# GroupNorm sums moved one channel on, corner taps in threes, weight maximum across partitions by TensorE, in a three-stage convolution and LSTM kernel

**Profiler page.** The page is one execution under the profiler, slowest core; times in us unless marked ns, Lnnn a source line. Parts: engine busy times, 40 slices in busy tenths (PEclk is TensorE's granted clock), DMA queues, the critical chain, the costliest instruction groups (busy, mean ns, idle before and its releaser), DMA issues.

```text
span 2190.6 us, 51073 instructions
## 1 busy us (share of the span) xinstructions
PE 1821.8 (83%) x20315; PEld 1349.6 (62%) x20315; DVE 1803.6 (82%) x5255; ACT 1160.6 (53%) x2377; POOL 287.0 (13%) x385
## 2 busy tenths in 40 slices
PE   6988977999365455378999999999999999999874
PEld 3433433444111111278999888998899888899763
DVE  4888775887597797678888999999999999888874
ACT  2666555676200000266766666666666666676653
POOL 3333324343011111000000000000000000000000
PEclk9999988999787788579999999999999999999985
DMA  7756663663578987765473344332333333425345
GB/s 296 279 218 240 234 245 145 243 262 129 195 276 331 341 305 281 192 119 100 92 125 73 71 87 95 83 73 51 65 71 68 66 78 67 94 55 98 63 77 109
DMA packets 214476, 333.68 MB, mean 152 GB/s; under 512 B 133728, under 2 KB 170848, under 8 KB 208096
## 3 DMA queue, kind: packets, MB, share of 16 engines
q1 hardware_dynamic: 195616, 238.44, 33.2%
q0 software_dynamic: 16896, 66.85, 16.8%
q10 hardware_dynamic: 1728, 25.17, 2.7%
HBM read 187.63 MB, written 133.96 MB: 147 GB/s over the span
## 4 chain that ended last, share of the span: by engine, by line
DVE 40%; PE 9%; ACT 7%; issue 3%; POOL 0%; DVEq 0%; ACTq 0%
PE gates_ps L939 8%; DVE kept L1047 7%; ACT tanh_c L1024 6%; DVE h_rows L1079 6%; DVE cell L1065 6%; DVE h_split L1092 5%; DVE h_split L1083 5%; DVE kept_sum L1052 4%; DVE new L1058 4%; DVE hsum L1102 3%; ACT gates L1013 1%; PE gates_ps L946 1%; POOL h_rows L908 0%; DVE h_rows L1034 0%; ACT cand L1016 0%
## 5 line engine op out<-in xcount | busy, mean ns | idle before, releaser
L939 PE MATMUL gates_ps<-x_split,gate_w_split 128*128 128x26 f16 (+48 forms) x7350 | 525.2, 222 | 3.9 <-issue 3.9
L939 PE MATMUL gates_ps<-h_split,gate_w_split 128*128 128x28 f16 (+46 forms) x7422 | 445.8, 210 | 64.6 <-DVE h_split L1083 58.4
L236 PE MATMUL conv_ps<-x_in,toep 128*128 128x512 f32 x1024 | 468.8, 613 | 21.1 <-POOL x_in L211 21.1
L939 PEld LDWEIGHTS gates_ps<-x_split,gate_w_split 128*128 128x128 f16 x7350 | 458.5, 98 | 11.3 <-issue 5.8
L939 PEld LDWEIGHTS gates_ps<-h_split,gate_w_split 128*128 128x128 f16 x7422 | 374.3, 98 | 90.2 <-DVE h_split L1083 79.3
L1024 ACT ACTIVATE tanh_c<-cell 128x36 f32<-128x36 f32 (+31 forms) x490 | 155.0, 316 | 410.0 <-DVE cell L1065 407.3
L1013 ACT ACTIVATE gates<-gates_ps,ps_scale 128x144 f32<-128x144 f32 (+31 forms) x490 | 339.5, 693 | 53.7 <-PE gates_ps L939 48.5
L236 PEld LDWEIGHTS conv_ps<-x_in,toep 128*128 128x128 f32 x1024 | 194.3, 195 | 247.8 <-issue 226.1
L571 PE MATMUL y_ps<-h_in,w_plain 128*128 128x512 f32 x256 | 169.3, 770 | 129.2 <-POOL h_in L600 62.8
L263 ACT ACTIVATE gate<-conv_ps 64x1024 f32<-64x1024 f32 x128 | 130.3, 1018 | 221.5 <-PE conv_ps L236 220.4
L939 PE MATMUL gates_ps<-hsum,gate_w_split 128*128 128x154 f16 (+60 forms) x2169 | 219.4, 245 | 28.1 <-DVE hsum L1102 22.9
(11 more groups left out here) (102 smaller groups left out, 1949.5 us busy)
## 6 DMA issues: line engine op xcount, KB each, us to landing
x_in<-x_tiles SPq DMA_DIRECT2D x32, 2312.0 KB, 8.7
out<-h_rows POOLq DMA_DIRECT2D x31, 2048.0 KB, 14.3
conv_scratch<-soft SPq DMA_DIRECT2D x32, 1024.0 KB, 6.1
h_in<-conv_scratch SPq DMA_DIRECT2D x64, 512.0 KB, 3.7
xr_in<-x_res SPq DMA_DIRECT2D x64, 512.0 KB, 4.5
toep<-toeplitz SPq DMA_DIRECT2D x32, 512.0 KB, 10.0
out<-skewed ACTq DMA_DIRECT2D x8, 2048.0 KB, 18.3
out<-skewed_last ACTq DMA_DIRECT2D x4, 2048.0 KB, 18.2
```

The costliest lines, as they stand in the source:

```text
L236: mm = pe.matmul(conv_ps[m % CONV_RING][:, bb * TILES:(bb + 2) * TILES], toep[g % SLOTS][:, c, right, :], rhs, start=(right == 0), stop=(r ...
L939: return pe.matmul(gate_ps[g], w_split[:, w_half, part, GATES.index(g), :], rhs, start=start, stop=stop, skip_group_check=True)
```

**Timings so far.**

| what | value |
|---|---|
| median of 3 runs | 2195.84 us (2195.38 to 2196.39) |
| profiled execution, its own time | 2192.38 us |
| its span in the profile | 2190.6 us |
| TensorE matmul busy in the span | 1821.8 us (83%) |
| VectorE busy | 1803.6 us (82%) |
| ScalarE busy | 1160.6 us (53%) |
| GpSimd busy | 287.0 us (13%) |
| granted TensorE clock, mean | 0.921 |

**Task.**

```python
def _gn(v, G=32, eps=1e-5):
    g = v.reshape(B_, H_, W_, G, C_ // G)
    m = jnp.mean(g, axis=(1, 2, 4), keepdims=True)
    s = jnp.var(g, axis=(1, 2, 4), keepdims=True)
    return ((g - m) / jnp.sqrt(s + eps)).reshape(v.shape)
...
    gate_A = jax.nn.sigmoid(ifft_real(gA_f[None] * x_f))     # circular 7x7 depthwise convolutions
    gate_B = jax.nn.sigmoid(ifft_real(gB_f[None] * x_f))
    a_t = a_spatial * gate_A        # a_spatial: the 7x7 kernel itself, so non-zero in a corner only
    b_t = b_spatial * gate_B
    # T = 8 steps of h = sigmoid(-a_t) * h + sigmoid(a_t) * softplus(b_t), in log space
    return h_final @ W_out + b_out
...
    x = x + _L0_conv_ref(_gn(x), ..., 8)
    x = x + _L1_conv_ref(_gn(x), ...)      # gates: x @ w + b + h @ u, five gates of 128 x 128 weights
```

**Patch.** In stage 1, TensorE's sum of means for the group after next moves from behind the third channel to behind the fourth, and the sum of squares from behind the fourth channel to behind the first channel of the next group. On VectorE the steps that make the partial squares move from before the third product to behind it. The 49 taps are made three at a time in groups 1 to 17 (one in the last), where they were seven at a time in every second group from 3 to 15. The weight maximum starts in group 19 where it was group 17, and goes over the partitions by a matmul of ones with a diagonal matrix and a VectorE maximum over its 128 columns, instead of GpSimd's all-reduce; a 128x128 identity is loaded for that.

```diff
@@ -61,8 +61,9 @@
 SLOTS = 4
 CONV_RING = 3
 STAT_AHEAD = 2
-TAP_GROUPS = (3, 5, 7, 9, 11, 13, 15)
-W_MAX_GROUP = 17
+TAPS_A_GROUP = 3
+TAP_GROUPS = range(1, 2 + K * K // TAPS_A_GROUP)
+W_MAX_GROUP = 19
 
 
 def hold(engine, sem, value, held):
@@ -88,7 +89,7 @@
     }
 
 
-def stage1(nc, keep, x_tiles, toeplitz, corner_x, corner_kernels, lstm_w, lstm_b, lstm_b_row, conv_out, stats_out):
+def stage1(nc, keep, x_tiles, toeplitz, corner_x, corner_kernels, identity, lstm_w, lstm_b, lstm_b_row, conv_out, stats_out):
 
 
 
@@ -117,6 +118,8 @@
         w = sb("gate_w", [P, 2 * NG * P])
         w_abs = sb("gate_w_abs", [P, 2 * NG * P])
         w_max = sb("w_max", [P, 4])
+        eye = sb("eye", [P, P])
+        max_diag = sb("max_diag", [P, P])
         w_scale = sb("w_scale", [P, 1])
         bias_row = sb("gate_bias_row", [P, NSIG * P])
         bias_rest = sb("gate_bias_rest", [P, 2, NSIG * P])
@@ -125,6 +128,7 @@
         conv_ps = [ctx.enter_context(nc.psum_tensor(f"conv_ps{r}", [P, B * TILES], F32)) for r in range(CONV_RING)]
         mean_ps = ctx.enter_context(nc.psum_tensor("mean_ps", [P, 512], F32))
         ssq_ps = ctx.enter_context(nc.psum_tensor("ssq_ps", [P, 512], F32))
+        wmax_ps = mean_ps[:, 2 * P:3 * P]
 
         x_loaded = [sem(f"x_loaded{s}") for s in range(SLOTS)]
         toep_loaded = [sem(f"toep_loaded{s}") for s in range(SLOTS)]
@@ -154,6 +158,7 @@
         prepared = sem("prepared")
         w_part_max = sem("w_part_max")
         w_all_max = sem("w_all_max")
+        w_max_read = sem("w_max_read")
 
         block = ctx.enter_context(nc.Block())
 
@@ -181,6 +186,7 @@
                 load(g)
             sp.dma_start(w[:], lstm_w).then_inc(w_loaded, 16)
             sp.dma_start(keep["bias"][:], lstm_b).then_inc(w_loaded, 16)
+            sp.dma_start(eye[:], identity).then_inc(w_loaded, 16)
             sp.dma_start(bias_row[:], lstm_b_row.partition_broadcast(P)).then_inc(w_loaded, 16)
             for g in range(G):
                 if g + SLOTS < G:
@@ -211,10 +217,6 @@
                     op = pool.tensor_scalar(xs, xs, shift_scale[s][:, 0, b:b + 1], shift_scale[s][:, 1, b:b + 1],
                                             ALU.add, ALU.mult)
                 op.then_inc(normed, 1)
-                if g == W_MAX_GROUP:
-                    hold(pool, w_part_max, 1, held)
-                    pool.partition_all_reduce(w_max[:, 1:2], w_max[:, 0:1], P, bass.bass_isa.ReduceOp.max
-                                              ).then_inc(w_all_max, 1)
 
         @block.tensor
         def _(pe):
@@ -237,6 +239,11 @@
                                        toep[g % SLOTS][:, c, right, :], rhs, start=(right == 0), stop=(right == 1))
                 mm.then_inc(conv_done, 1)
 
+            def spread_weight_max():
+
+                pe.wait_ge(w_part_max, 1)
+                pe.matmul(wmax_ps, all_ones[:], max_diag[:], start=True, stop=True).then_inc(w_all_max, 1)
+
             pe.wait_ge(ones_set, 1)
             for g in range(STAT_AHEAD):
                 sum_of_means(g)
@@ -245,13 +252,17 @@
                 pe.wait_ge(normed, g + 1)
                 pe.wait_ge(toep_loaded[g % SLOTS], 16 * (g // SLOTS + 1))
                 channel(g, 0)
+                if STAT_AHEAD <= g + 1 < G:
+                    sum_of_squares(g + 1)
                 channel(g, 1)
                 channel(g, 2)
+                channel(g, 3)
+                if g == W_MAX_GROUP + 1:
+                    spread_weight_max()
+                if g == W_MAX_GROUP + 4:
+                    pe.wait_ge(w_max_read, 1)
                 if g + STAT_AHEAD < G:
                     sum_of_means(g + STAT_AHEAD)
-                channel(g, 3)
-                if g + STAT_AHEAD < G:
-                    sum_of_squares(g + STAT_AHEAD)
 
         @block.scalar
         def _(act):
@@ -348,31 +359,35 @@
                 op.then_inc(prepared, 1)
                 dve.wait_ge(prepared, chained[0])
 
-            def corner_taps(p):
+            def corner_taps(turn):
 
                 acc = keep["corner_conv"]
-                if p == 0:
+                if turn == 0:
                     dve.wait_ge(corner_loaded, 32)
                     dve.tensor_reduce(keep["tap_sum"][:], keep["kernels"][:, 1, :], mybir.AxisListType.X, ALU.add)
-                for q in range(K):
+                for k in range(turn * TAPS_A_GROUP, min((turn + 1) * TAPS_A_GROUP, K * K)):
+                    p, q = divmod(k, K)
                     src = corner[:, K - 1 - p:2 * K - 1 - p, (K - 1 - q) * B:(2 * K - 1 - q) * B]
-                    tap = keep["kernels"][:, 1, p * K + q:p * K + q + 1]
-                    if p == q == 0:
+                    tap = keep["kernels"][:, 1, k:k + 1]
+                    if k == 0:
                         chain(dve.tensor_scalar(acc[:], src, tap, None, ALU.mult))
                     else:
                         chain(dve.scalar_tensor_tensor(out=acc[:], in0=src, scalar=tap, in1=acc[:],
                                                        op0=ALU.mult, op1=ALU.add))
 
             def largest_weights():
-                dve.wait_ge(w_loaded, 48)
+                dve.wait_ge(w_loaded, 64)
                 chain(dve.tensor_scalar(w_abs[:].bitcast(I32), w[:].bitcast(I32), 0x7FFFFFFF, None, ALU.bitwise_and))
-                dve.tensor_reduce(w_max[:, 0:1], w_abs[:], mybir.AxisListType.X, ALU.max).then_inc(w_part_max, 1)
+                chain(dve.tensor_reduce(w_max[:, 0:1], w_abs[:], mybir.AxisListType.X, ALU.max))
+                dve.tensor_scalar(max_diag[:], eye[:], w_max[:, 0:1], None, ALU.mult).then_inc(w_part_max, 1)
                 dve.memset(keep["w_bias"][:], 0.0)
 
             def weight_scale():
 
                 dve.wait_ge(w_all_max, 1)
-
+                op = dve.tensor_reduce(w_max[:, 1:2], wmax_ps, mybir.AxisListType.X, ALU.max)
+                op.then_inc(w_max_read, 1)
+                dve.wait_ge(w_max_read, 1)
                 chain(dve.tensor_scalar(w_max[:, 2:3], w_max[:, 1:2], TINY, None, ALU.max))
                 chain(dve.tensor_scalar(w_max[:, 3:4].bitcast(I32), w_max[:, 2:3].bitcast(I32), EXPONENT, None,
                                         ALU.bitwise_and))
@@ -423,9 +438,9 @@
                     part_means(g + STAT_AHEAD)
                 multiply(g, 1)
                 extra(g)
+                multiply(g, 2)
                 if g + STAT_AHEAD < G:
                     part_squares(g + STAT_AHEAD)
-                multiply(g, 2)
                 multiply(g, 3)
                 if g:
                     softplus(g - 1)
...
@@ -1216,6 +1231,7 @@
         "w_out": a[c0 + "W_out"],
         "b_out": a[c0 + "b_out"].reshape(C, 1),
         "group_mean": np.kron(np.eye(G, dtype=np.float32), np.full((GC, GC), 1.0 / GC, np.float32)),
+        "identity": np.eye(C, dtype=np.float32),
         "lstm_w": np.stack([np.stack([a[c1 + k + g] for g in GATES], 1) for k in "wu"], 1).reshape(C, -1),
         "lstm_b": np.stack([a[c1 + "b" + g] for g in GATES], 1),
         "lstm_b_row": np.stack([a[c1 + "b" + g] for g in GATES[:NSIG]]).reshape(-1),
```

More of the change, by code:

```diff
@@ L1126, in _, with build @@
                         kept_parts(k + 1)
-def build(nc, out, x_tiles, toeplitz, x_res, corner_x, corner_kernels, w_out, b_out, group_mean, lstm_w, lstm_b, lstm_b_row):
+def build(nc, out, x_tiles, toeplitz, x_res, corner_x, corner_kernels, w_out, b_out, group_mean, identity, lstm_w, lstm_b, lstm_b_row):
     conv = nc.dram_tensor("conv_scratch", (G * 2, P, B * TILES), F32, kind="Internal").ap()
@@ L1135, in build @@
         kept = kept_buffers(nc, ctx)
-        stage1(nc, kept, x_tiles, toeplitz, corner_x, corner_kernels, lstm_w, lstm_b, lstm_b_row, conv, stats)
+        stage1(nc, kept, x_tiles, toeplitz, corner_x, corner_kernels, identity, lstm_w, lstm_b, lstm_b_row, conv, stats)
         x2_last = ctx.enter_context(nc.sbuf_tensor("skewed_last", [P, S_LEN], F32))
```

**Outcome.** The kernel now needs 2.7% less time.

The kernel after takes 2133.62 us (median of 4 runs, 2133.26 to 2134.10) beside 2195.61 us of the kernel before in the same comparison: 62.0 us less. The ratio on record is 0.9728, interval 0.9711 to 0.9744 (the two medians divide to 0.9718). The forecast was 2148 us, 2138 to 2168.

A forecast was written before the change was run, and what follows sets the result against it. Stage 1 was taken as bound by TensorE's convolution matmuls wherever nothing makes it wait. Savings of 21 + 32 - 1 = 52 us, less 4 for taps not quite fitting, gave 48 us: 2148 us, between 2138 and 2168.

The forecast's parts named there:

- The all-reduce, forecast at 21 us less 1: Stage 1 weight maximum: replacing GpSimd's all-reduce saves 21 us of TensorE idling, 1 us given back for diagonal, maximum and waits.
- The tapped groups, forecast at 32 us less 4: Stage 1 groups 3 to 16: 2.3 us saved in each of 14, 32 us, less 4 where taps do not fit.
- The estimate of 14.7 us a group: Stage 1 groups 3 to 16 after the change: 14.7 us each, not 14.2, from 17.0 before.
- the later squares leave TensorE nothing to spare before the normalised tile: Stage 1: squares before the fourth product make variance and normalisation about 1 us later, so TensorE meets GpSimd's normalisation without slack.
- The forecast's doubt whether three taps would fit: VectorE in stage 1: three taps, 1.8 us a group, only about fit its slack; 4 us taken off.
- The other groups stay as they are: Stage 1 groups outside 3 to 16, which at times wait for sums, were to keep their length.
- The rival, slower at 2212 us: Stage 1: later normalisation and taps hold all 32 groups at 17.0 us, costing 37 against 21 saved; slower given 0.02.

**Why the gain was larger than forecast.**

**The main cause.** The forecast counted 48 us, 20 for the all-reduce and 28 for the groups with taps, and 62.0 were measured: the all-reduce cost more than the idle time in TensorE's row. With GpSimd's all-reduce put back into the kernel after, it took 2161.37 us: there the all-reduce is worth 27.8 us, and sums, squares and taps together the other 34.3 us (2195.7 to 2161.4). So the all-reduce accounts for some 8 us of the 14 that were missed, and the rest for 6. The split depends on the order of the changes: taking the all-reduce out of the kernel before, alone, gave 22.7 us, with an interval of some 5 us either way, and a wait of 2.40 us for the new maximum that the kernel after does not have. Spreading the taps alone gave 24.1 us and moving sums and squares alone 23.4 us. These two mostly cure the same thing: with seven taps ahead of the squares, TensorE waited 1.9 to 2.4 us for them in every second group, and its clock fell behind most of these waits.

**The all-reduce, forecast at 21 us less 1: mis-sized, and this is the step that failed.** I took the 21.14 us that TensorE's row showed as idle for the whole cost. The profile before already had more. The matmuls behind the wait ran at a lower clock (24 of them in 12.87 us in place of 10.56, 2.3 us), and the two groups around it took 54.3 us, where two groups without side work took 29.7 in the mean; after the change they take 29.4, 24.9 us less. In the order after, the cost is larger again. With the all-reduce put back there, TensorE idled 25.68 us, eight matmuls behind it lost 2.0 us, and the two groups took 56.9 us in place of 30.1, 26.7 us of the 27.8 that its return cost. A wait has to be priced by how much longer its groups become, and in the order that it is removed from.

**Why it costs more in the order after.** The forecast took the all-reduce to begin with the 26.71 us that pass on GpSimd ahead of its row. But 18.9 of them were a wait that the profile does not name: the program lets GpSimd wait there for VectorE's maximum of the weights, which ended at 316.04 us in the kernel before. VectorE's timeline:

```profile
308.32 0.16 DVE L316 TENSOR_SCALAR var_eps<-ssq_ps 128x4 f32<-128x4 f32 x1
...
314.55 1.49 DVE L369 TENSOR_REDUCE w_max<-gate_w_abs 128x1 f32<-128x1280 f32 x1
```

From there to GpSimd's next operation (332.17) it is 16.1 us. The variance of the next tile had been there since 308.48, so its normalisation came 23.7 us late, and TensorE idled 21.14 of them: 2.5 us were slack. With the all-reduce put back into the kernel after, the normalisation came 25.6 us late (7.6 of them the wait for the maximum, 18.1 the all-reduce), and TensorE idled all of them: 25.68 us. So there is no slack in the order after. Had the all-reduce stood behind the next normalisation in GpSimd's order, the 7.6 us of waiting could have been spared with GpSimd still doing the work; no run tried that.

The Trainium skill, page "GPSIMD Engine Reference", section "When to use GPSIMD", lists the cross-partition reduce among the things for which GpSimd is the only option. The measurement says otherwise for the maximum of 128 values: a diagonal, a matmul with ones and a VectorE maximum took 0.28, 0.38 and 0.29 us, and TensorE's rows of the kernel after have no wait for them, where the all-reduce held GpSimd for 16.1 us once its input was there.

**The tapped groups, forecast at 32 us less 4: the size of a group was right, the sum in part by luck.** Groups 3 to 16 fell from 16.65 to 14.67 us each, 27.8 us between the two traces. The estimate of 14.7 us a group was right. Its reason, that the later squares leave TensorE nothing to spare before the normalised tile, holds in part: with the squares alone put back ahead of the third product, the kernel took 2127.31 us, 6.3 us less than after, at 14.43 us a group, where 14.2 is a group without a wait. So this part of the change is a loss, hidden under the gain of the others. The forecast's doubt whether three taps would fit was not needed: TensorE's longest wait in that stretch was 0.5 us. The 4 us taken off for it met the 27.8 by chance, as the 17.0 us a group before came from a pair in which the clock fell, and in the profiled run it did not fall in all pairs. Where it fell in all seven, with only a 64 KB load added to the kernel before, the same groups took 16.9 us each, 31.1 us more than after.

**"The other groups stay as they are": nearly.** They gave 1.4 us. The 14.2 us that I read as the group without side work was the shorter of two that alternated before, 14.2 and 15.5 us, so they averaged 14.9, a little above the 14.6 after.

**What the forecast had no term for.** Some 8 us of the 62.0 lie outside stage 1 or outside the profiled run. The profiled execution of the kernel before was 3.2 us under its median. A kernel with the same matmuls in the same order (only a 64 KB load was added; 2193.53 us, no difference) ended stage 1 4.4 us later in its profile, 3.4 us of it because the clock fell in two more places. From the end of stage 1's matmuls to the end of the span the kernel before had 1639.1 us and the kernel after 1634.7, and the six other kernels 1635.9 to 1637.4, in no order that follows the all-reduce, the taps or the moves. I count these 4.4 us as scatter between executions; that was not tested further.

**The rival, slower at 2212 us,** needed the later normalisation and the taps to hold all groups at 17.0 us. Only the two groups with the weight splitting came near that, 16.1 and 17.3 us, and they took 16.8 and 17.3 us before.

**The clock's share.** The granted clock over 80 to 300 us rose from 0.96 to 1.00. Where it fell behind a wait for squares, 24 matmuls took 12.26 us in place of 10.56, 1.7 us. That happened behind five of the seven tapped groups in the profiled run of the kernel before (8.5 us) and behind all seven with the 64 KB load added (12 us), out of 34 us. Either part alone kept the clock up there, with waits for squares of 0.5 to 1.2 us, which is one reason why their gains do not add. The forecast held this share without naming it, as it took the length of whole pairs of groups.

**What to carry to other kernels.**

Price a stall by the lengthening of its groups and not by the idle time in one row: what the engine loses afterwards, to a lower clock and to an order without slack, belongs to it. Where the profile names no cause for an idle stretch, look in the program for what the engine waits on there, as GpSimd waited for VectorE's maximum here. Two changes that cure the same wait do not add up; taking each alone shows it, and undoing each part of a finished change shows whether one of them costs, as the moved squares did here (6.3 us). When side work on one engine stands ahead of something that another engine asks for in order, either the size of the piece or the place of the request will do.

**What the runs showed of the hardware.**

A wait of 2.35 us inside an otherwise full stream of matmuls was mostly followed by a fall of TensorE's clock towards the lower of its two levels, but not each time. In the kernel before, the clock stayed up behind one such wait and fell behind the next; TensorE's timeline:

```profile
116.24 0.39 PE L227 MATMUL ssq_ps<-ssq,all_ones 128*128 128x4 f32 x2 [2.36 <-DVE ssq L310]
116.48 10.57 PE L236 MATMUL conv_ps<-x_in,toep 128*128 128x512 f32 x24
...
148.57 0.46 PE L227 MATMUL ssq_ps<-ssq,all_ones 128*128 128x4 f32 x2 [2.35 <-DVE ssq L310]
148.89 12.18 PE L236 MATMUL conv_ps<-x_in,toep 128*128 128x512 f32 x24
```

The granted clock behind a later wait of that length (stretch, length, TensorE busy, granted clock, DMA share, GB/s) is 0.73 of full speed in the mean over 6.3 us, and then 1.00 again. The busy DMA engines of that stretch (0.94) do not explain it: behind the wait where the clock stayed up, over 116.4 to 122.7 us, it was 1.00 at a DMA share of 0.95.

```profile
250.70:257.00 6.30, 6.30 (x12) 0.73 0.94 398
257.00:264.00 7.00, 7.00 (x19) 1.00 0.38 154
```

Behind waits of up to 1.17 us it did not fall in any group from 80 to 300 us of the kernel with only the sums and squares moved, whose clock is 1.00 over that stretch. Behind a wait of 2.23 us near 413 us the kernel after still made 24 matmuls in 10.56 us; behind a wait of that same length the kernel with only the moves took 13.62. The Trainium skill, page "TensorE: Matmul & The Clock Gate", section "Part 1: The HAM clock gate", calls the number of matmuls that run at the lower clock at a kernel's start run-variable for one and the same kernel. The runs here show the like behind a wait: 10.56 us in one run and 12.26 us in another for the same 24 matmuls behind the same wait of 1.90 us, in two kernels that differ by an unused 64 KB load. It may also be why the kernel after, with one wait for squares of about 2 us left in place of eight, had 4 runs within 0.9 us of each other, and the kernel before 24 runs within 8.2 us; that was not tried by itself.

GpSimd's all-reduce shows 0.38 us of work in its row, but it held the engine far longer. In the five kernels that have it, its row starts 7.8 to 10.4 us behind the end of VectorE's maximum that it waits for, and the next operation starts 7.2 to 7.9 us behind its row: 15.5 to 18.1 us in all. What fills these stretches was not found.
